# Moving the self-attention products and sums of a Perceiver layer to VectorE alone, and the residuals into PSUM

### Which function is being tuned?

```python
x = x + cross_attention(layernorm(x), ctx)       # 2 heads, causal: only the first 128 of 2048 keys count
# self-attention over S = 4 positions, 16 heads of 8, toroidal bias (1 where i = j or neighbours)
xt = layernorm(x) @ w_tor.T + b_tor
q, k, v = split(xt @ in_proj_w.T + in_proj_b)
scores = einsum('bhqd,bhkd->bhqk', q * 8 ** -0.5, k) + bias
x = x + einsum('bhqk,bhkd->bhqd', softmax(scores), v) @ out_w.T + out_b
# 8 experts, 2 for each token, hidden width 512
ys = gelu(xs @ w1[e]) @ w2[e]
x = x + scatter_add(ys * weight) + bias
```

### Which lines change?

GpSimd keeps only its constants, the gates and the powers. The products are laid out with nine places for each head: eight products and a constant that holds the toroidal bias divided by the scale, so that one sum gives score and bias; the scale goes into the exponential. Epsilon becomes an extra group in the statistics. The first residual and the output bias are put into PSUM by matmuls against the identity, the output projection accumulates on top, and so do the experts' scattered sums. Keys are summed on TensorE, except for the last query, whose pairs VectorE adds first. The order on all engines changes with it, and there are fewer warm matmuls.

```diff
-    OT_BANK = [2, 3, 4, 5]
-    SO_BANK = [6, 1, 2, 3]
+    OT_BANK = [2, 5, 2, 5]
+    X2_BANK = [0, 4]
-    GATHER_BANK = [0, 4, 5, 3]
+    GATHER_BANK = [5, 3, 6, 1]
-    TURN_WARM = 4
-    LAST_WARM = 6
-    GATHER_WARM = 3
+    TURN_WARM = 1
+    LAST_WARM = 2
+    GATHER_WARM = 2
...
-        stats = [sb(f"stats{i}", [128, S, 6]) for i in range(3)]
+        stats = [sb(f"stats{i}", [128, S, 9]) for i in range(3)]
-        qk = sb("qk", [128, S, S, D])
+        qk = sb("qk", [128, S, S, H, HD + 1])
... GpSimd
+            for i in range(3):
+                g.memset(stats[i][:, :, 6:8], 0.0).then_inc(s["eps_done"], 1)
+                g.memset(stats[i][:, :, 8:9], D * EPS).then_inc(s["eps_done"], 1)
...
+            g.memset(qk[:, :, :, :, HD:HD + 1], 1.0 / QSCALE).then_inc(s["tor_zeroed"], 1)
...
             for t in range(S):
-                pool.wait_ge(s["var_eps_done"], 2 + t)
-                g.tensor_tensor(rstd[1][:, t:t + 1], var_eps[1][:, t:t + 1], half[:, 0:1], ALU.pow).then_inc(s["rstd_done"], 1)
-            for t in range(1, S):
-                pool.wait_ge(s["qkv_done"], t + 1)
-                g.tensor_tensor(qk[:, 0:t, t], qkv[:, 0:t, 0], qkv[:, t:t + 1, 1].to_broadcast([128, t, D]), ALU.mult).then_inc(s["qk_pool"], 1)
-  (head4, head2, sc0 of the last key; x1b; pn, pv, pv2 of the last query; x2b)
+                pool.wait_ge(s["mv_done"], S + t + 1)
+                g.tensor_tensor(rstd[1][:, t:t + 1], mv[1][:, t, 1:2], half[:, 0:1], ALU.pow).then_inc(s["rstd_done"], 1)
... ScalarE
-            for k in range(G):
-                turned(k)
             for i in range(2):
                 act.wait_ge(s["scd_done"], i + 1)
-                a.activation(expd[...], scd[...], ACT.Exp)
+                a.activation(expd[...], scd[...], ACT.Exp, scale=QSCALE)
+                if i == 0:
+                    turned(0)
+                    turned(1)
+            turned(2)
... VectorE
+            def products(q0, q1, k0, k1):
+                dve.wait_ge(s["qkv_done"], max(q1, k1))
+                ...
+                v.tensor_tensor(out_qk, heads_of(queries), heads_of(keys), ALU.mult).then_inc(s["qk_done"], 1)
+            products(0, 1, 0, 3)
+            products(1, 2, 0, 3)
+            head_sums(0, 1, 0, 3, 1)
+            products(2, 3, 0, 3)
+            head_sums(1, 2, 0, 3, 2)
+            head_sums(2, 3, 0, 3, 3)
+            slots_taken(2)
+            slots_taken(3)
+            products(0, 3, 3, 4)
+            head_sums(0, 3, 3, 4, 4)
...
+            def after_exp(i):
+                exp_sum(i, pair[i])
+                inverse(i, pair[i])
+                probabilities(i, pair[i])
+                for q in (2 * i, 2 * i + 1):
+                    weigh_values(q, 0, 2)
+                    weigh_values(q, 2, S)
+                    if q == S - 1:
+                        v.tensor_tensor(pv2[:], pv[:, q, 0:2], pv[:, q, 2:4], ALU.add).then_inc(s["pv2_done"], 1)
+            row_max(0, pair[0])
+            less_max(0, pair[0])
+            products(3, 4, 0, 4)
+            head_sums(3, 4, 0, 4, 5)
+            after_exp(0)
+            row_max(1, pair[1])
+            less_max(1, pair[1])
+            (gates read)
+            after_exp(1)
             for w in range(S + 1):
+                if w < S:
+                    dve.wait_ge(s["x2_ps"], w // 2 + 1)
+                    norm_stats(2, x2_of(w), w)
+                    norm_mv(2, w)
+                if w:
+                    norm_apply(2, x2_of(w - 1), w - 1)
... TensorE
+            probs_out(1)
+            probs_turned(2)
             (matmul of wqkv)
-            probs_out(1)
-            probs_turned(2)
+            probs_out(2)
+            probs_turned(3)
             (matmul of bqkv)
-            probs_out(2)
-            probs_turned(3)
...
+            def residual(t):
+                out_t = bank[X2_BANK[t // 2]][:, t % 2 * D:(t % 2 + 1) * D]
+                mm(out_t, ident[:], x1[:, t], start=(t % 2 == 0), stop=False, skip_group_check=True)
+                mm(out_t, ident[:], row_sb[:, 1, :], start=False, stop=True, skip_group_check=True)
...
             summed(0)
+            summed(1)
             through_out_w(0)
-            summed(1)
             summed(2)
             through_out_w(1)
             summed(3)
```

More of the change, by code:

```diff
@@ L60, in perceiver_layer @@
     QKV_BANK = [4, 7, 1, 6]
-    OT_BANK = [2, 3, 4, 5]
-    SO_BANK = [6, 1, 2, 3]
+    OT_BANK = [2, 5, 2, 5]
+    X2_BANK = [0, 4]
     RANK_BANK = 7
     WARM_BANK = 6
-    TURN_BANK = [0, 7, 0]
+    TURN_BANK = [3, 7, 3]
     GATE_BANK = 1
-    GATHER_BANK = [0, 4, 5, 3]
+    GATHER_BANK = [5, 3, 6, 1]
     GATHER_REST = 7
@@ L72, in perceiver_layer @@
     YS_BANK = [[2, 2], [2, 2], [2, 6]]
-    SUM_BANK = [0, 4]
     XNT2_BANK = [0, 3, 4, 6]
@@ L110, in perceiver_layer @@
         mask = sb("mask", [128, XH, B])
-        tor = sb("tor", [128, S, S])
         half = sb("half", [128, S])
@@ L126, in perceiver_layer @@
         pick_w = sb("pick_w", [128, TOPK, S, E])
-        stats = [sb(f"stats{i}", [128, S, 6]) for i in range(3)]
+        stats = [sb(f"stats{i}", [128, S, 9]) for i in range(3)]
         mv = [sb(f"mv{i}", [128, S, 2]) for i in range(3)]
-        var_eps = [sb(f"var_eps{i}", [128, S]) for i in range(3)]
         rstd = [sb(f"rstd{i}", [128, S]) for i in range(3)]
@@ L161, in perceiver_layer @@
         pv = sb("pv", [128, S, S, D])
-        pv2 = sb("pv2", [128, S, S // 2, D])
+        pv2 = sb("pv2", [128, 2, D])
         oT = sb("oT", [128, S, B])
-        x2 = sb("x2", [128, S, D])
         x2b = sb("x2b", [128, S, D])
@@ L192, in perceiver_layer @@
         names = """owner_zeroed owner_low owner_pad x_in ctx_in ws_in route_in bias_in bqkv_zeroed rows_in most_done res_done out_done acc_done
-        ident_zeroed ident_done ones_done  half_done ones_b_done tri_done iota_done var_eps_done
+        ident_zeroed ident_done ones_done  half_done ones_b_done tri_done iota_done eps_done
         rstd_done idx_done mask_zeroed mask_done slot_done xbp_done tor_zeroed tor_done pick_done pickw_done
-        gate_done      qkv_done qk_pool head4_done head2_done sc0_pool
-        x1b_done expr_done pn_pool pv_pool pv2_pool x2b_done wc_in fold_ps fold_done kq_ps kq_done vp_ps vp_done
+        gate_done      qkv_done expr_done x2b_done wc_in fold_ps fold_done kq_ps kq_done vp_ps vp_done
         score_done exp_done probT_ps probT_done wqkv_ps wqkv_done bqkv_ps bqkv_done turn_ps turn_done xnT_ps xnT_done
@@ L200, in perceiver_layer @@
         mv_done picked_done xnT0_done rank_ps code_done score_ps take_done vp_mid_done rsum_done xo_ps x1a_done
-        x1_done qk_done sc0_done sc_done scm_done exps_done pn_done pv_done pv2_done gates_ps gates_read so_ps
-        x2_done  slot_gate_done xg_done yT_done ys_ps  sum_ps""".split()
+        x1_done qk_done sc_done scm_done exps_done pn_done pv_done pv2_done gates_ps gates_read x2_ps
+        slot_gate_done xg_done yT_done ys_ps  sum_ps""".split()
         s = {n: sem(n) for n in names}
@@ L255, in _ @@
                    allow_small_or_imprecise_dtypes=True).then_inc(s["iota_done"], 1)
+            for i in range(3):
+                g.memset(stats[i][:, :, 6:8], 0.0).then_inc(s["eps_done"], 1)
+                g.memset(stats[i][:, :, 8:9], D * EPS).then_inc(s["eps_done"], 1)
             pool.wait_ge(s["half_done"], 1)
-            pool.wait_ge(s["var_eps_done"], 1)
             for i in range(2):
-                g.tensor_tensor(rstd[0][:, 2 * i:2 * i + 2], var_eps[0][:, 2 * i:2 * i + 2], half[:, 0:2], ALU.pow).then_inc(s["rstd_done"], 1)
+                pool.wait_ge(s["mv_done"], 2 * i + 2)
+                g.tensor_tensor(rstd[0][:, 2 * i:2 * i + 2], mv[0][:, 2 * i:2 * i + 2, 1], half[:, 0:2], ALU.pow).then_inc(s["rstd_done"], 1)
             pool.wait_ge(s["route_in"], 32)
@@ L284, in _ @@
                             ALU.add).then_inc(s["xbp_done"], 1)
-            g.memset(tor[:], 0.0).then_inc(s["tor_zeroed"], 1)
+            g.memset(qk[:, :, :, :, HD:HD + 1], 1.0 / QSCALE).then_inc(s["tor_zeroed"], 1)
             pool.wait_ge(s["tor_zeroed"], 1)
@@ L290, in _ @@
                     n = (i == j) + ((i + 1) % S == j) + ((i - 1) % S == j)
-                    if n:
-                        g.memset(tor[:, i, j:j + 1], float(n)).then_inc(s["tor_done"], 1)
+                    if n != 1:
+                        g.memset(qk[:, i, j, :, HD:HD + 1], float(n) / QSCALE).then_inc(s["tor_done"], 1)
             pool.wait_ge(s["pick_done"], TOPK)
@@ L309, in _ @@
[L309 to L326, removed]
@@ L327, in _ @@
-            pool.wait_ge(s["pv_pool"], 1)
-            g.tensor_tensor(pv2[:, t], pv[:, t, 0:2], pv[:, t, 2:4], ALU.add).then_inc(s["pv2_pool"], 1)
-            for t in range(S):
[L331 to L335, removed]
+                pool.wait_ge(s["mv_done"], S + t + 1)
@@ L337, in _ @@
+                g.tensor_tensor(rstd[1][:, t:t + 1], mv[1][:, t, 1:2], half[:, 0:1], ALU.pow).then_inc(s["rstd_done"], 1)
```

(190 more changed lines are left out.)

6 lines of the change are left out of this document (removed).

### What did one profiled run look like?

One profiled execution on the slowest core, in us unless ns is written; L12 is line 12 of the kernel. 1 busy time (PEld: TensorE's weight loads), 2 busy tenths in 40 slices (PEclk: granted clock), 3 DMA queues, 4 the chain that ended last, 5 costly groups with the idle time before them and its releaser, 6 DMA issues.

```text
span 70.6 us, 1109 instructions
## 1 busy us (share of the span) xinstructions
PE 61.1 (87%) x353; PEld 45.3 (64%) x353; DVE 39.2 (55%) x141; ACT 24.6 (35%) x67; POOL 20.4 (29%) x57
## 2 busy tenths in 40 slices
PE   5997899999999599996699986999999999979600
PEld 1243386747643357964576447999999999958500
DVE  1034999978979999999987461011024011312610
ACT  2405628896343254201056212722550522400000
POOL 5405996012452888067033570000000000000000
PEclk9999999999999999999999999999999999999997
DMA  0696999999300000000000000000000000000022
GB/s 0 235 349 152 292 353 346 423 416 418 149 5 0 0 9 0 0 0 0 0 0 0 0 0 0 0 0 5 9 0 0 0 0 0 0 0 9 9 77 85
DMA packets 3627, 5.89 MB, mean 83 GB/s; under 512 B 673, under 2 KB 2338, under 8 KB 3618
## 3 DMA queue, kind: packets, MB, share of 16 engines
q1 hardware_dynamic: 3474, 5.52, 22.4%
q10 hardware_dynamic: 144, 0.26, 1.0%
HBM read 5.52 MB, written 0.26 MB: 82 GB/s over the span
## 4 chain that ended last, share of the span: by engine, by line
PE 53%; DVE 29%; issue 5%; POOL 5%; ACT 1%; DVEq 1%
PE bank L939 13%; PE bank L926 13%; PE bank L725 5%; DVE pv L618 5%; PE bank L951 4%; DVE qk L536 3%; DVE xn L530 3%; PE bank L738 3%; POOL rstd L301 3%; PE bank L742 3%; PE bank L765 2%; POOL rstd L332 2%; DVE sc L542 2%; PE bank L946 2%; DVE xg L672 2%
## 5 line engine op out<-in xcount | busy, mean ns | idle before, releaser
L417 ACT ACTIVATE hid<-bank 128x336 f32<-128x336 f32 x16 | 7.2, 450 | 11.4 <-PE bank L926 10.4
L926 PE MATMUL bank<-xg,w_sb 128*128 128x168 f32 x64 | 10.3, 307 | 0.9 <-DVE xg L672 0.9
L677 DVE COPY yT<-bank 128x168 f32<-128x168 f32 x8 | 2.7, 333 | 15.0 <-PE bank L939 15.0
L939 PE MATMUL bank<-hid,w_sb 128*128 128x168 f32 x64 | 10.5, 307 | 0.5 <-DVE yT L677 0.5
L926 PEld LDWEIGHTS bank<-xg,w_sb 128*128 128x128 f32 x64 | 9.4, 190 | 1.1 <-issue 1.1
L939 PEld LDWEIGHTS bank<-hid,w_sb 128*128 128x128 f32 x64 | 9.4, 190 | 0.7 <-issue 0.7
L721 PE MATMUL bank<-warm 128*128 128x512 bf16 x27 | 7.0, 379 | 0.0
L725 PE MATMUL bank<-const-float32-0.0 128*32 128x512 f32 (+1 forms) x6 | 3.8, 808 | 0.8 <-PEq L1038 0.8
L301 POOL TENSOR_TENSOR rstd<-var_eps,half 128x1 f32<-128x1 f32 x4 | 2.4, 611 | 6.7 <-DVE var_eps L526 6.7
L721 PEld LDWEIGHTS bank<-warm 128*128 128x128 bf16 x27 | 2.6, 99 | 2.4 <-issue 0.6
L530 DVE TENSOR_SCALAR xn<-x,mv,rstd 128x128 f32<-128x128 f32 x8 | 3.0, 370 | 2.0 <-POOL rstd L332 1.5
(11 more groups left out here) (124 smaller groups left out, 113.1 us busy)
## 6 DMA issues: line engine op xcount, KB each, us to landing
w_sb<-in_w SPq DMA_DIRECT2D x8, 512.0 KB, 8.2
ws_sb<-in_w_self SPq DMA_DIRECT2D x1, 320.0 KB, 4.3
x_sb<-in_x SPq DMA_DIRECT2D x1, 256.0 KB, 3.8
wc_sb<-in_w_cross ACTq DMA_DIRECT2D x1, 256.0 KB, 3.0
ctx_sb<-in_ctxT SPq DMA_DIRECT2D x1, 256.0 KB, 4.2
out<-acc SPq DMA_DIRECT2D x2, 128.0 KB, 2.7
row_sb<-in_rows SPq DMA_DIRECT2D x1, 192.0 KB, 4.5
idx_sb<-in_exp_idx SPq DMA_DIRECT2D x1, 4.0 KB, 3.8
```

What stands on the lines that cost most here:

```text
L417: a.activation(hidr[:, e % 2, 2 * c:2 * c + 2], bank[HR_BANK[e % 2][c]][:, 0:2 * WIDE].rearrange("p (c n) -> p c n", c=2), ACT.Gelu).then_ ...
L926: last = mm(bank[HR_BANK[e % 2][c // 2]][:, c % 2 * WIDE:(c % 2 + 1) * WIDE], w1_sb[:, e, c * 128:(c + 1) * 128], xg[:, e].rearrange("p t ...
L939: last = mm(bank[YT_BANK][:, 0:WIDE], w2_sb[:, e, c], hidr[:, e % 2, c], start=(c == 0), stop=(c == FC - 1))
```

### How fast was the old version?

| quantity | value |
|---|---|
| median of 3 runs | 72.71 us (72.53 to 72.74) |
| the profiled execution's own time | 72.38 us |
| its span | 70.6 us |
| mean granted TensorE clock | 0.993 of full speed |
| PE busy | 61.1 us, 87% |
| VectorE (DVE) busy | 39.2 us, 55% |
| ScalarE (ACT) busy | 24.6 us, 35% |
| GpSimd (POOL) busy | 20.4 us, 29% |

### Did it help?

The kernel now needs 1.5% more time.

The kernel became slightly slower: 73.81 us against 72.65 us before, ratio 1.015. The 95% interval, 1.0102 to 1.0197, leaves out 1, so the loss is small but clear of noise. The profiled execution took 73.57 us with a span of 71.7 us, and its mean granted TensorE clock was 0.970.

A forecast was written before the change was run, and what follows sets the result against it. VectorE was taken to set the pace through self-attention, ending near 34.9 us as before; the normalization and gather chain behind it saves 2.0 us, with the expert stage and end unchanged. Predicted 70.7 us, range 69.6 to 72.5.

The forecast's parts named there:

- The first expert matmul: Behind the last normalization: expected near 40.9 us, for 42.88 before, held there by gathers and two warm matmuls; 2.0 us saved.
- VectorE's sum: Self-attention on VectorE with GpSimd out: products, sums, values and small steps take about 12.5 us, ending near 34.9 us.
- the tail: Second residual to last normalization, 4.9 us before: additions leave the loop, groups overlap; last normalization near 38.9 us, 2.0 us saved.
- the first product start at 22.4 us: Start of VectorE's stretch: needs three token groups of q, k and v, third copy at 22.68 us before; perhaps 22.4.
- the moved work on TensorE: Ahead of the first product: moved PE work and the dropped epsilon step bring 22.68 us to perhaps 22.4.
- The 4.2 us: VectorE's self-attention stretch: slots, maximum, exponent sums, inverse, probabilities, gates and pair sum together take 4.2 us.
- VectorE's products would be cheaper alone: Self-attention with GpSimd out: 0.5 us for each of four 384-element products, 0.65 for the 512, 2.9 for values.
- the rival I named: Around the gather TensorE drops to half clock, doubling first expert matmuls' 2.52 us and the gathers: about 73.8 us; slower 0.12.

The follow-up runs named there:

- The program with only the gap filled: Kernel after the change, with seven more warm matmuls between the second and third turn, where TensorE idled; ratio 0.9984 against the kernel before.

### Why was the prediction wrong?

I forecast 70.7 us, 2 us faster; the kernel took 73.81 us, 1.5% slower than before. The first expert matmul came at 44.12 us, 3.2 us later than the 40.9 I forecast: 1.34 us of waiting for TensorE that I had put at nothing, 1.17 more in VectorE's sum and 0.98 of late start, less 0.27 in the tail.

**The main cause** is that TensorE, which the forecast left out of this stretch, became what the third normalization waits for. It came late, because the change put ScalarE's copies of the turned one-hot matrices behind the first exponential: the third turn needs a copy, and TensorE stood idle for 1.53 us ahead of it. Then the key sums of the first two queries ran at half clock (granted clock 0.50 from 33.5 to 36.5 us) and took 3.21 us, and VectorE waited 1.34 us behind its last pair sum. With nine more warm matmuls, in whose trace the clock stayed at 1.0, the same sums took 1.95 us, the wait was 0.07 us although the third turn was as late, and the kernel took 72.4 us. With ScalarE's copies put back ahead of the exponentials, TensorE was on time; the clock fell all the same, the wait shrank to 0.14 us, and the kernel took 72.3 us. The wait needs both at once: half clock on a late engine costs 1.3 us, and either alone cost 0.07 to 0.14 us.

**The second cause is the late start.** I let the first product start at 22.4 us; it started at 23.38. The change moved the matmul of the folded bias behind the last group's turned probabilities; its copy on ScalarE ended at 17.63 us, and TensorE, which needs it for the first projection, stood idle 0.40 us and started its first projection at 17.77 us for 16.81 before; the other three followed back to back. I had booked the moved work on TensorE as a gain. With the old order put back the first product started at 22.37 us and the kernel took 72.5 to 72.7 us. With this and ScalarE's copies both put back, the rest of the change is worth something: 71.24 us, ratio 0.9837 against the kernel before.

**VectorE's sum was 1.2 us short, in the small steps.** I had 12.5 us from the first product to the end of the pair sum; it took 13.67 (37.05 - 23.38), and as much with the start moved (36.02 - 22.37 = 13.65). Counted from start to start, products (2.85 us for 2.65), sums (2.83 for 2.8) and values (2.81 for 2.9) came close to the forecast. The 4.2 us for slots, maxima, exponent sums, inverses, probabilities, gates and the pair sum were 5.2, and for these the forecast gave no working. A sum of 128 inputs, its reciprocal and the 128 products, each waiting for the one before, took 1.11 us for a pair of queries (30.52 to 31.63), so that each small operation cost its whole length, 0.29 to 0.36 us. In the kernel before, where the steps of two pairs alternate, five such operations took 1.29 us (29.37 to 30.66), 0.26 each.

**That VectorE's products would be cheaper alone was right.** A product of 512 elements took 1.01 us beside a GpSimd product and 0.69 with GpSimd idle. The value products took 2.3 ns for each element before (3.58 us for 1,536, with GpSimd at work for two thirds of that time) and 1.4 after (1.43 us for 1,024). The Trainium skill's GPSIMD Engine Reference, section Specifications, says that GpSimd shares its SBUF interfaces with VectorE and contends with its operations of two SBUF inputs; the trace agrees, with these numbers.

**The gain in the tail was right.** From the last pair sum to the first expert matmul I forecast 6.0 us (34.9 to 40.9) for 7.98 before; without the wait for TensorE it was 5.73 (38.39 to 44.12). No run takes the parts of this gain apart.

| time or length, us | forecast | measured |
|---|---|---|
| first product starts | 22.4 | 23.38 |
| first product to end of pair sum | 12.5 | 13.67 |
| wait for TensorE | none | 1.34 |
| from there to the first expert matmul | 6.0 | 5.73 |
| first expert matmul | 40.9 | 44.12 |

**The clock was the rival I named, in another place.** I saw it fall around the gather, doubling the 2.52 us of the first expert matmuls, for 73.8 us. It had recovered by then: those matmuls took 2.52 us again. That its time came out almost to the digit is luck: it was made of 1.34 us of waiting, a late start and a longer VectorE stretch, less the gain in the tail.

What starts the fall is not settled. It followed the 24 narrow gate matmuls (3 columns each, 2.26 us) in every trace that kept them together with one warm matmul right ahead and two behind, with or without an idle gap ahead of them; it was absent in the trace with warm matmuls among them, and in the trace of the kernel before, with four warm matmuls ahead and six behind. The program with only the gap filled kept a mean clock of 0.989 to 0.995 in three executions, at 72.29 to 72.40 us, and fell to 0.970 and 0.969 in two, at 73.68 and 73.66. Nor did the kernel before always keep its clock: three executions had a mean of 0.961 to 0.965 and took 72.38 to 72.75 us, no longer than others at 0.99 and more. Where it fell in them no trace shows.

### What carries over to other kernels?

When work changes its place in one engine's order, ask what each other in-order queue now waits for: two copies put behind an exponential held a matmul queue back until its slack was gone, and only then did a fall of the clock, which cost 0.14 us without that, cost 1.3 us. Price a chain of small dependent operations by their full durations, and independent ones by their distances from start to start. Before a reordering is booked as a gain, follow each moved result to its first reader: the bias came later, and the projections started a microsecond later for it.

### What did the runs show of the hardware?

TensorE's clock fell from 2.4 to 1.2 GHz with next to no idle time on the row of TensorE. In the kernel with the filled gap it was busy for 0.97 or more of each microsecond from 25 to 33 us, the last 2.3 us of them with matmuls of three columns, and the clock still went to 0.50 by 33.5 us. Two of its windows (PE busy is the second figure, the granted clock the third from the end):

```profile
32.00:33.00 1.00, 1.00 (x13) 1.00 (x13) 1.00 (x4) 0.00 (x0) 0.00 (x0) 1.00 0.00 0
...
34.00:35.00 1.00, 1.00 (x7) 1.00 (x6) 0.97 (x7) 0.71 (x2) 0.00 (x0) 0.50 0.00 0
```

A busy row is no sign that the clock will hold. The Trainium skill's page TensorE: Matmul & The Clock Gate, section on the HAM clock gate, says that the gate follows how busy the array has recently been and knows two states, 1.2 and 2.4 GHz. The trace agrees in the two levels (1.00 and 0.50 in whole windows); what the gate takes for busy no run here shows.

The same program may keep its clock in one execution and lose it in the next: the one with only the gap filled kept it in three and lost it in two, 1.3 us apart. A single trace does not tell which a kernel does.
